# W1 fetched per tile into eight buffers, two tiles' W1 product over two banks, third batch's output projection ahead of half of the last v product

## The chip, the cores and the metric

The kernel runs on one core of a Trainium2 chip. The metric is the device time of one execution in microseconds (us), of which the median over the runs is taken. The engines are TensorE (PE, its weight loads shown as PEld), VectorE (DVE), ScalarE (ACT), GpSimd (POOL) and SyncE (SP), which here only issues DMAs.

## The reference, cut to what it computes

A pre-norm block: linear attention with 16 heads over 4 batches of 512 tokens, then a mixture of 8 experts with one expert per token. All tensors are float32, D = 128, F = 512.

```python
x = x + attn(layernorm(x))       # q, k through elu+1; out = (q kv / (q . sum k)) @ wo + bo
h = layernorm(x)                 # 2048 tokens of 128
probs = softmax(h @ Wr)          # 8 experts
e = argmax(probs); p = max(probs)
x = x + p * (gelu(h @ W1[e] + b1[e]) @ W2[e] + b2[e])
```

## The kernel before

**Attention, by batch.** A batch is J = 4 tiles of 128 tokens. For each batch PE transposes the normalised rows (`normalised_T`), multiplies them into q, k and v (`product_q`, `product_k`, `product_v`), forms k-transposed-v (`product_ks`), multiplies q by it (`product_nd`), transposes the scores (`scores_T`) and applies the output projection together with the router's columns (`product_o`). DVE and ACT do what lies between: `copy_v` and `copy_scT` on ACT move results out of PSUM, `head_blocks`, `inverse` and `attend` on DVE turn the products into scores, `residual`, `moments2`, `route`, `first_best` and `choose` give x1, its moments and the chosen expert. The four batches are skewed by one step: batch s's q, k, v run while batch s-1 is in its second half. Every engine's order is written out by hand, and an engine works strictly through its own list; semaphores tie the lists together.

**Routing.** `rank_sums(b)` and `counts(b)` on PE count tokens by expert. `slots(b)` on DVE turns that into a row of a DRAM table, `top_probability(b)` gives p, and POOL scatters the rows of the batch there, four indirect DMAs a batch (`scatter_rows`, line 344). The table is cut into SLOT_TILES = 23 tiles of 128 rows with one expert each. EARLY = 5 of them are known from the first three batches (`expert_a`, `start_a`, computed at lines 737 to 748, an experts' table and a table of start rows); the other 18 from all four (`expert_b`, `start_b`, lines 806 to 826, the "late chain").

**Expert loop.** For tile i: SP loads its rows (line 286 for the five early ones, line 294 for the late ones), DVE normalises them (`normal_rows`, hb), PE transposes (`slots_T`, line 1037), ACT copies (tT), PE multiplies by W1[e] in four chunks (`hidden`, line 1044), ACT applies gelu in four pieces (`gelu`, line 499), PE multiplies by W2[e] (`down`, line 1055), DVE adds the result to the row (`output_rows`, line 788) and POOL scatters it to the output (line 351). PE's order is `slots_T(i+2)`, `hidden(i+1)`, `down(i)`. All of W1 (2 MB) is loaded at the start into `w1_sb`; DVE copies the expert's 128 x 512 from there into one of four buffers `w1_st` (`stage_w1`, line 767), since an expert's number is read from a register.

`keep_warm(n)` issues n bf16 matmuls of 128 x 512 whose result is not used; `WARM_LAST` gives their numbers at five places around the last batch. SP's list after the opening loads is: wait for `start_a` and read five values into registers, wait for batches 0 to 2 to be in the table, five loads; wait for `start_b` and read 18 values, wait for batch 3, 18 loads.

Of the kernel before, what the change touches and what calls it, by code (L numbers as in the profile page):

```python
# [27 lines left out]
P = 128  # L28
# [4 lines left out]
WARM_LAST = (2, 6, 3, 8, 16)  # L33


def preln_linear_attention_moe(nc, x, wcat, bias, W1, b1, W2, b2, out):
# [12 lines left out]
    W1_RING = 4  # L49
# [16 lines left out]
    with ExitStack() as ctx:  # L66
# [10 lines left out]
        w1_sb = sb("w1_sb", [P, E, F])  # L77
# [120 lines left out]
        hid_ps = [bank(2), bank(3)]  # L198
        y_ps = [bank(5), bank(6)]
# [4 lines left out]
        b1_in, b2_in, w1_in, w2_in = sem("b1_in"), sem("b2_in"), sem("w1_in"), sem("w2_in")  # L204
# [30 lines left out]
        h_s, tT_mm, tT_s, w1_s = sem("h_s"), sem("tT_mm"), sem("tT_s"), sem("w1_s")  # L235
        hid_mm, hid_s, y_mm, xb_s, y_s = sem("hid_mm"), sem("hid_s"), sem("y_mm"), sem("xb_s"), sem("y_s")
# [23 lines left out]
        @block.sync  # L260
        def _(sp):
            for h in range(2):
                hs = slice(h * J // 2, (h + 1) * J // 2)
                sp.dma_start(x_sb[:, hs, :], x_v[0][:, hs, :]).then_inc(x0_in[h], 16)
            for b in range(1, B):
                sp.dma_start(x_sb[:, tiles(b), :], x_v[b]).then_inc(x_in[b], 16)
            sp.dma_start(b1_sb[:], b1).then_inc(b1_in, 16)
            for h in range(2):
                es = slice(h * E // 2, (h + 1) * E // 2)
                sp.dma_start(w1_sb[:, es, :], W1[es].rearrange("e d f -> d e f")).then_inc(w1_in, 16)  # L270
# [6 lines left out]
            sp.dma_start(rows_dram.rearrange("(r n) c -> r n c", n=REGION)[0:E, REGION - P:, :].rearrange("r p c -> p r c"),  # L277
                         pad_rows[:].unsqueeze(1).broadcast_to([P, E, ROW])).then_inc(pads_out, 16)


            sp.wait_ge(early_start, 1)
            at = tile_values(mybir.EngineType.SP, start_a, (E + 1) * REGION - P)
# [7 lines left out]
            at = tile_values(mybir.EngineType.SP, start_b, (E + 1) * REGION - P)  # L290
            sp.wait_ge(pads_out, 16)
            sp.wait_ge(rows_out[B - 1], 16 * J)
            for i in range(EARLY, SLOT_TILES):
                sp.dma_start(slot[:, i, :], rows_dram[bass.ds(at[i - EARLY], P), :]).then_inc(slot_in[i], 16)
            sp.wait_ge(y_out, 16 * SLOT_TILES)
# [111 lines left out]
        def _(act):  # L407
# [88 lines left out]
            def gelu(i):  # L496
                act.wait_ge(hid_mm, i + 1)
                for c in range(FC):
                    act.activation(hid[:, i % 2, c, :], hid_ps[i % 2][:, c * P:(c + 1) * P], ACT.Gelu,  # L499
# [18 lines left out]
        def _(dve):  # L518
# [198 lines left out]
            residual(B - 2)  # L717
            head_blocks(B - 1)
            moments2(B - 2)
# [44 lines left out]
            def stage_w1(i):  # L764
                if i >= W1_RING:
                    dve.wait_ge(hid_mm, i - W1_RING + 1)
                dve.tensor_copy(w1_st[:, i % W1_RING, :],  # L767
                                w1_sb[:].rearrange("p e f -> p (e f)")[:, bass.ds(expert[i] * F, F)]).then_inc(w1_s, 1)

# [21 lines left out]
            dve.wait_ge(w1_in, 32)  # L791
            for i in range(W1_RING):
                stage_w1(i)

            for i in range(W1_RING):
                normal_rows(i)
# [40 lines left out]
            for i in range(SLOT_TILES):  # L837
                if i + W1_RING == EARLY:
                    dve.wait_ge(late_expert, 1)
                if late_group(i + W1_RING):  # L840
                    expert += late_values(mybir.EngineType.DVE, i + W1_RING)
                if i + W1_RING < SLOT_TILES:
                    stage_w1(i + W1_RING)
                    normal_rows(i + W1_RING)
# [8 lines left out]
        def _(pe):  # L853
# [50 lines left out]
            def product_v(b):  # L904
# [5 lines left out]
                for j in range(J):  # L910
                    last = pe.matmul(v_ps[:, j, :], xnT[:, b * J + j, :], w_sb[:, WR:WR + DE], start=False,  # L911
                                     stop=j >= J - 2)
                last.then_inc(v_mm, 1)
# [85 lines left out]
            product_v(0)  # L999
# [3 lines left out]
            for s in range(1, B):  # L1003
# [9 lines left out]
                product_v(s)  # L1013
                product_o(s - 1)
            product_ks(B - 1)
# [22 lines left out]
            def hidden(i):  # L1038
                pe.wait_ge(tT_s, i + 1)
                pe.wait_ge(w1_s, i + 1)  # L1040
                if i >= 2:
                    pe.wait_ge(hid_s, (i - 1) * FC)
                for c in range(FC):
                    last = pe.matmul(hid_ps[i % 2][:, c * P:(c + 1) * P], w1_st[:, i % W1_RING, c * P:(c + 1) * P],  # L1044
                                     tT[:, i % RING, :], start=True, stop=True)
                last.then_inc(hid_mm, 1)

            def down(i):
                if i == 0:
                    pe.wait_ge(w2_in, 16 * FC)  # L1050
                pe.wait_ge(hid_s, (i + 1) * FC)
# [56 lines left out]
```

## Time and profile before

| | us |
|---|---|
| runs | 109.59, 110.69, 110.81 |
| median | 110.69 |
| the profiled execution | 109.37 |
| its span, first to last instruction | 107.6 |
| PE busy | 92.8 (86%) |
| DVE busy | 72.2 (67%) |
| ACT, POOL busy | 53.8, 54.7 |

The span is divided roughly like this: attention until about 52 us, the turn to the expert loop from 52 to 60 us, the expert loop from 60 to 102 us, and 5 us in which the last rows leave. Times in the rows below are counted from the span's start. Busy shares are averages over these parts, so each part is read by its own rows.

### The profile page before, as it was taken

The numbers are of one execution on the slowest core, as the hardware profiler recorded it, in microseconds if no ns is written. First come the engines' busy times: TensorE is split into PE (matmuls) and PEld (weight loads), VectorE is DVE, ScalarE is ACT, GpSimd is POOL, SyncE is SP. The second block draws the span as 40 slices with busy tenths as digits, with TensorE's granted clock in tenths as the row PEclk, the third lists the DMA queues.
The fourth block names the chain that finished last, engine by engine and source line by source line (L and its number), as shares of the span: only waits on it lengthen the run. The fifth ranks groups of instructions, "written<-read, shape, count | busy, mean of one in ns | idle before, by whom it ended". The sixth has DMA issues, their size and how long they took to land.

```text
span 107.6 us, 2548 instructions
## 1 busy us (share of the span) xinstructions
PE 92.8 (86%) x698; PEld 78.0 (72%) x700; DVE 72.2 (67%) x314; ACT 53.8 (50%) x176; POOL 54.7 (51%) x84
## 2 busy tenths in 40 slices
PE   4999989999999799495598999999999999999700
PEld 1344787898898685262347999999999999999500
DVE  5699551939779779777798869677675866834200
ACT  3142975683923721020505676776757667575400
POOL 4086883003069578575367137554636455463640
PEclk9999999999999999999999999999999999999996
DMA  2999999950001101011231146651010010101000
GB/s 64 367 281 400 347 292 288 329 121 0 0 22 42 47 27 50 25 50 50 52 102 50 31 117 154 170 136 51 18 37 27 22 40 9 33 24 31 0 0 0
DMA packets 12125, 10.52 MB, mean 98 GB/s; under 512 B 1472, under 2 KB 9920, under 8 KB 12112
## 3 DMA queue, kind: packets, MB, share of 16 engines
q1 hardware_dynamic: 10576, 7.88, 26.6%
q0 software_dynamic: 1248, 2.14, 6.0%
q10 hardware_dynamic: 288, 0.34, 0.9%
q8 instruction: 6, 0.10, 0.4%
q14 instruction: 7, 0.06, 0.2%
HBM read 7.68 MB, written 3.13 MB: 100 GB/s over the span
## 4 chain that ended last, share of the span: by engine, by line
PE 69%; DVE 9%; issue 6%; ACT 5%; DMA 3%; POOL 2%; POOLq 1%; SPq 0%; ACTq 0%
PE psum L1044 19%; PE psum L1055 19%; PE psum L986 6%; PE psum L928 4%; PE psum L879 4%; PE psum L911 4%; PE psum L946 3%; DMA x_sb<-in_x_dram 3%; DVE sc L601 3%; PE psum L937 2%; PE psum L891 2%; PE psum L1037 2%; DVE zed L597 2%; ACT xn L421 1%; DVE st L538 1%
## 5 line engine op out<-in xcount | busy, mean ns | idle before, releaser
L351 POOL DMA_INDIRECT out_dram<-slot x23 | 22.3, 969 | 22.3 <-DVE slot L788 21.0
L499 ACT ACTIVATE hid<-psum,b_sb 128x128 f32<-128x128 f32 x92 | 26.3, 370 | 13.9 <-PE psum L1044 13.3
L1055 PE MATMUL psum<-w_sb,hid 128*128 x184 | 24.5, 276 | 1.1 <-ACT hid L499 1.1
L1044 PE MATMUL psum<-tT,w_st 128*128 128x128 f32 x184 | 24.4, 276 | 0.3 <-ACT tT L494 0.3
L1055 PEld LDWEIGHTS psum<-w_sb,hid 128*128 128x128 f32 x184 | 22.4, 192 | 1.4 <-issue 1.4
L1044 PEld LDWEIGHTS psum<-tT,w_st 128*128 128x128 f32 x184 | 22.4, 192 | 0.5 <-ACT tT L494 0.5
L344 POOL DMA_INDIRECT routed_rows<-rows,slot_at x16 | 16.1, 1009 | 11.8 <-DVE rows L666 8.6
L788 DVE SCALAR_TENSOR_TENSOR slot<-psum,slot 128x128 f32<-128x128 f32 x23 | 8.1, 350 | 12.5 <-PE psum L1055 12.5
L986 PE MATMUL psum<-ones_bf 128*128 128x512 bf16 x47 | 14.2, 443 | 1.6 <-DVE ones_bf L519 1.5
L767 DVE COPY w_st<-w_sb 128x512 f32 x23 | 9.4, 421 | 1.4 <-issue 0.8
L986 PEld LDWEIGHTS psum<-ones_bf 128*128 128x128 bf16 x49 | 5.1, 109 | 6.8 <-issue 2.2
L774 DVE TENSOR_SCALAR hb<-slot 128x128 f32<-128x128 f32 x23 | 7.7, 352 | 0.7 <-DMA slot<-routed_rows 0.7
L778 DVE SCALAR_TENSOR_TENSOR slot<-b_sb,slot 128x128 f32<-128x128 f32 x23 | 8.0, 347 | 0.0
L494 ACT COPY tT<-psum 128x128 f32<-128x128 f32 x23 | 6.3, 280 | 2.9 <-PE psum L1037 2.9
L421 ACT ACTIVATE xn<-x_sb,nmr,rs 128x128 f32<-128x128 f32 x14 | 5.9, 486 | 2.2 <-POOL nmr L328 2.2
L337 POOL TENSOR_TENSOR rows<-ve,minus_half 128x4 f32<-128x4 f32 x4 | 4.2, 1050 | 3.8 <-DVE ve L622 3.7
L1037 PE MATMUL psum<-ident,hb 128*128 128x128 f32 x23 | 6.1, 273 | 0.0
L928 PEld LDWEIGHTS psum<-kvd,qT 128*128 128x128 f32 x32 | 4.4, 190 | 1.9 <-issue 1.9
L608 DVE TENSOR_TENSOR rows<-psum,x_sb 128x512 f32<-128x512 f32 x4 | 2.8, 692 | 3.8 <-PE psum L946 3.8
L879 PE MATMUL psum<-v_sb,k_sb 128*128 128x144 f32 x32 | 4.6, 288 | 0.4 <-issue 0.4
L937 PE MATMUL psum<-ident,sc 128*128 128x128 f32 x16 | 2.6, 286 | 2.5 <-DVE sc L601 2.5
L891 PE MATMUL psum<-xnT,w_sb 128*128 128x512 f32 x8 | 4.5, 646 | 0.2 <-ACT xnT L426 0.2
(157 smaller groups left out, 144.6 us busy)
## 6 DMA issues: line engine op xcount, KB each, us to landing
w_sb<-in_W_dram SPq DMA_DIRECT2D x2, 1024.0 KB, 8.6
w_sb<-in_W_dram SPq DMA_DIRECT2D x4, 512.0 KB, 9.9
slot<-routed_rows SPq DMA_DIRECT2D x23, 66.0 KB, 2.0
x_sb<-in_x_dram SPq DMA_DIRECT2D x3, 256.0 KB, 4.0
routed_rows<-pad_rows SPq DMA_DIRECT2D x1, 528.0 KB, 6.8
b_sb<-in_b_dram SPq DMA_DIRECT2D x1, 512.0 KB, 6.7
out_dram<-slot POOLq DMA_INDIRECT x23
w_sb<-in_wcat_dram ACTq DMA_DIRECT2D x1, 264.5 KB, 3.7
```

The lines of the kernel that those rows point to most:

```text
L344: pool.indirect_dma_start(out=rows_dram, out_offset=bass.IndirectOffsetOnAxis(ap=slot_at[:, t:t + 1].bitcast(U32), axis=0), in_=rows[:, t, ...
L351: pool.indirect_dma_start(out=out_flat, out_offset=bass.IndirectOffsetOnAxis(ap=slot[:, i, NUMBER:NUMBER + 1].bitcast(U32), axis=0), in_=s ...
L499: act.activation(hid[:, i % 2, c, :], hid_ps[i % 2][:, c * P:(c + 1) * P], ACT.Gelu, bias=b1_sb[:, bass.ds(expert[i] * FC + c, 1)]).then_i ...
L767: dve.tensor_copy(w1_st[:, i % W1_RING, :], w1_sb[:].rearrange("p e f -> p (e f)")[:, bass.ds(expert[i] * F, F)]).then_inc(w1_s, 1)
L778: dve.scalar_tensor_tensor(out=slot[:, i, xs], in0=b2_sb[:, bass.ds(expert[i] * D, D)], scalar=slot[:, i, PROB:PROB + 1], in1=slot[:, i, x ...
L788: dve.scalar_tensor_tensor(out=slot[:, i, xs], in0=y_ps[i % 2][:, 0:D], scalar=slot[:, i, PROB:PROB + 1], in1=slot[:, i, xs], op0=ALU.mult ...
L879: last = pe.matmul(ks_ps, k_sb[:, t, :], v_sb[:, t, E:VW], start=j == 0, stop=j == J - 1)
L928: last = pe.matmul(nd_ps[:, j, :], qT[:, b, j * P:(j + 1) * P], kvd[:, b, :], start=True, stop=True)
L986: pe.matmul(dst, ones_bf[:, 0:P], ones_bf[:], start=True, stop=True)
L1037: pe.transpose(tT_ps[i % 2][:, 0:P], hb[:, i % H_RING, :], ident[:]).then_inc(tT_mm, 1)
L1044: last = pe.matmul(hid_ps[i % 2][:, c * P:(c + 1) * P], w1_st[:, i % W1_RING, c * P:(c + 1) * P], tT[:, i % RING, :], start=True, stop=True)
L1055: last = pe.matmul(y_ps[i % 2][:, 0:D], hid[:, i % 2, c, :], w2_sb[c][:].rearrange("p e d -> p (e d)")[:, bass.ds(expert[i] * D, D)], star ...
```

## The change

It has four parts.

1. W1 isn't loaded whole. SP fetches W1 of tile i's expert (256 KB) straight into one of eight buffers `w1_st`: the first five after `expert_a` is known, the next three after `expert_b`, and each further one behind a slot load; from tile 8 on a fetch waits until the hidden product eight tiles back is done. DVE's `stage_w1` copies are gone.
2. For the first and the last tile (`ALONE`) two chunks of the W1 product go to a second PSUM bank, with a semaphore of their own after the first two, so that gelu of these can start then; `down` of these tiles waits for two pieces at a time.
3. In the last attention step PE does half of `product_v(3)`, then `product_o(2)`, then the other half. On DVE `moments2(2)` stands ahead of `head_blocks(3)`.
4. The last group of `keep_warm` has 6 matmuls in place of 16.

```diff
-WARM_LAST = (2, 6, 3, 8, 16)
+WARM_LAST = (2, 6, 3, 8, 6)
-    W1_RING = 4
+    W1_RING = 8
+    W1_AHEAD = 3
...
+        hid2_ps = bank(7)
+        ALONE = (0, SLOT_TILES - 1)
...
+            def fetch_w1(i):
+                if i >= W1_RING:
+                    sp.wait_ge(hid_mm, i - W1_RING + 1)
+                sp.dma_start(w1_st[:, i % W1_RING, :], w1_rows[bass.ds(expert[i] * D, D), :]).then_inc(w1_in[i], 16)
+            sp.wait_ge(early_expert, 1)
+            expert = list(tile_values(mybir.EngineType.SP, expert_a, E - 1))
+            for i in range(EARLY):
+                fetch_w1(i)
...
+            sp.wait_ge(late_expert, 1)
+            expert += tile_values(mybir.EngineType.SP, expert_b, E - 1)
+            for i in range(EARLY, EARLY + W1_AHEAD):
+                fetch_w1(i)
             sp.wait_ge(late_start, 1)
...
+                if i + W1_AHEAD < SLOT_TILES:
+                    fetch_w1(i + W1_AHEAD)
...
+            moments2(B - 2)
             head_blocks(B - 1)
-            moments2(B - 2)
...
-            dve.wait_ge(w1_in, 32)
-            for i in range(W1_RING):
-                stage_w1(i)
...
-                product_v(s)
+                bias_v(s)
+                ahead = J if s + 1 < B else J // 2
+                product_v(s, range(ahead))
                 product_o(s - 1)
+                if ahead < J:
+                    product_v(s, range(ahead, J))
...
+                    if i in ALONE and c == FC // 2 - 1:
+                        last.then_inc(half_mm, 1)
...
+                    if i in ALONE and c % (FC // 2) == 0:
+                        pe.wait_ge(hid_s, i * FC + c + FC // 2)
```

In the rows of order below, each is an instruction with its line, what it writes and reads, and the semaphores it waits for. First PE, in the last attention step, before: v product of batch 3 (line 911), output projection of batch 2 (942 to 946), ks (879), two warm matmuls (986), nd (928), six warm matmuls and the counts (981).

```order
L911 MATMUL psum<-w_sb,xnT 128x136 x4
L942 MATMUL psum<-bias_rows,sel 128x136 [waits scT_s]
L943 MATMUL psum<-bias_rows,sel 128x408
L946 MATMUL psum<-w_sb,scT 128x136 x4
L879 MATMUL psum<-v_sb,k_sb 128x144 [waits v_s,k_s]
L879 MATMUL psum<-v_sb,k_sb 128x144 x3
L986 MATMUL psum<-ones_bf 128x512 x2
L928 MATMUL psum<-kvd,qT 128x144 [waits x1_s,lg_s,sc_s,rkm_s,kvd_s,q_s]
L928 MATMUL psum<-kvd,qT 128x144 x3
L986 MATMUL psum<-ones_bf 128x512 x6
L981 MATMUL psum<-total,ones16 128x8 [waits total_s,rkm_s]
```

The same place in the changed kernel, where lines have shifted by 12 or 13 (923 is v, 955 to 959 the projection, 889 ks, 999 warm, 941 nd, 994 counts):

```order
L923 MATMUL psum<-w_sb,xnT 128x136 x2
L955 MATMUL psum<-bias_rows,sel 128x136 [waits scT_s]
L956 MATMUL psum<-bias_rows,sel 128x408
L959 MATMUL psum<-w_sb,scT 128x136 x4
L923 MATMUL psum<-w_sb,xnT 128x136 x2
L889 MATMUL psum<-v_sb,k_sb 128x144 [waits v_s,k_s]
L889 MATMUL psum<-v_sb,k_sb 128x144 x3
L999 MATMUL psum<-ones_bf 128x512 x2
L941 MATMUL psum<-kvd,qT 128x144 [waits x1_s,lg_s,sc_s,rkm_s,kvd_s,q_s]
L941 MATMUL psum<-kvd,qT 128x144 x3
L999 MATMUL psum<-ones_bf 128x512 x6
L994 MATMUL psum<-total,ones16 128x8 [waits total_s,rkm_s]
```

Two of the four v matmuls moved from ahead of the projection to behind it, directly ahead of ks, which waits for `v_s`, the copy of v.

Next SP between the early and the late slot loads, before:

```order
L286 ISA
L286 DMA slot<-routed_rows 128x132
L248 TENSOR_LOAD start_b [waits late_start]
L294 ISA [waits rows_out3,pads_out]
L294 DMA slot<-routed_rows 128x132
L294 ISA
L294 DMA slot<-routed_rows 128x132
```

And changed, from the last early slot load (297) on; line 251 reads a table into registers, 286 is `fetch_w1`, 309 a late slot load:

```order
L297 DMA slot<-routed_rows 128x132
L251 TENSOR_LOAD expert_b [waits late_expert]
L286 ISA
L286 DMA w1_st<-in_W1_dram 128x512
L286 ISA
L286 DMA w1_st<-in_W1_dram 128x512
L286 ISA
L286 DMA w1_st<-in_W1_dram 128x512
L251 TENSOR_LOAD start_b [waits late_start]
L309 ISA [waits rows_out3,pads_out]
L309 DMA slot<-routed_rows 128x132
L286 ISA [waits hid_mm]
```

A second register load and three fetches of W1 came in ahead of the first late slot load, and a fetch now stands behind each.

Last DVE before the loop, changed: the end of `top_probability(3)` (687), the first slots' rows (789) and the start of the late chain (817).

```order
L687 RECIPROCAL rows<-exsum 128x4 [waits exsum_s]
L789 TENSOR_SCALAR hb<-slot 128x128 [waits slot_in0]
L789 TENSOR_SCALAR hb<-slot 128x128 [waits slot_in1]
L789 TENSOR_SCALAR hb<-slot 128x128 [waits slot_in2]
L789 TENSOR_SCALAR hb<-slot 128x128 [waits slot_in3]
L817 TENSOR_SCALAR count_up<-psum 128x8 [waits cnt_mm]
```

Before, eight instructions stood between the first row here and the second: four register computations and four copies of W1 (line 767).

## Rows read from the trace of the kernel before

**Rows 1.** The chain of waits, two of 23 tiles' groups: start us, us, what.

```profile
64.51 0.89 PE psum L1044 x8
65.40 0.89 PE psum L1055 x8
```

**Rows 2.** Timeline, 37 to 41 us: start us, us, engine, line, tiles [idle before <-releaser].

```profile
37.16 0.57 ACT L443 COPY scT<-psum 128x512 f32<-128x512 f32 x1
...
37.80 0.61 ACT L439 COPY v_sb<-psum 128x544 f32<-128x544 f32 x1
...
39.15 0.69 DVE L608 TENSOR_TENSOR rows<-psum,x_sb 128x512 f32<-128x512 f32 x1 [0.58 <-PE psum L946]
...
40.13 0.31 DVE L593 TENSOR_TENSOR kvd<-psum,head_mask 128x144 f32<-128x144 f32 x1 [0.19 <-PE psum L879]
...
40.35 0.86 DVE L617 BATCH_NORM_STATS2 st<-rows 128x6 f32<-128x128 f32 x4
```

**Rows 3.** The chain of waits, 36 to 44 us.

```profile
36.78 0.98 PE psum L911 x8
...
39.11 0.98 PE psum L879 x8
...
41.76 1.29 PE psum L986 x6
```

**Rows 4.** Timeline, 42 to 58 us.

```profile
42.76 0.21 DVE L649 TENSOR_REDUCE total<-onehot 128x8 f16<-128x32 f16 x1
...
49.16 0.97 POOL L344 DMA_INDIRECT routed_rows<-rows,slot_at  x1 [0.30 <-issue]
...
53.66 1.43 DVE L767 COPY w_st<-w_sb 128x512 f32 x4
...
55.01 1.11 DVE L774 TENSOR_SCALAR hb<-slot 128x128 f32<-128x128 f32 x4
...
56.04 0.16 DVE L806 TENSOR_SCALAR count_up<-psum 128x8 int32<-128x8 f32 x1
...
57.17 0.28 DVE L813 TENSOR_REDUCE expert_b<-past 128x18 int32<-128x126 f32 x1
```

**Rows 5.** Register loads on the DMA queue's engine SP: ns min/median/max, start us.

```profile
L248 SPq TENSOR_LOAD <-start_a x1: 737/737/737, 47.3 to 47.3; - x1
...
L248 SPq TENSOR_LOAD <-start_b x1: 1453/1453/1453, 59.6 to 59.6; - x1
```

**Rows 6.** DMA issues of lines 286 and 294, in order of time.

```profile
51.69 2.45 SPq L286 DMA_DIRECT2D slot<-routed_rows  x5
61.28 9.90 SPq L294 DMA_DIRECT2D slot<-routed_rows  x18
```

**Rows 7.** DMAs of lines 266, 286 and 344: issue ns, landing us.

```profile
L266 SPq DMA_DIRECT2D x_sb<-in_x_dram x3: 423/432/432, 1.7 to 2.6; - x3
...
DMA to landing us min/median/max: 1.8/2.1/2.7
...
DMA to landing us min/median/max: 2.3/2.3/3.7
```

**Rows 8.** Timeline, 59 to 65 us.

```profile
59.45 1.15 PE L1055 MATMUL psum<-w_sb,hid 128*128 x8 [0.54 <-ACT hid L499]
...
63.25 0.35 DVE L774 TENSOR_SCALAR hb<-slot 128x128 f32<-128x128 f32 x1 [0.65 <-DMA slot<-routed_rows]
...
64.23 0.27 PE L1037 MATMUL psum<-ident,hb 128*128 128x128 f32 x1
```

**Rows 9.** Timeline, 100 to 104 us.

```profile
100.83 1.15 PE L1055 MATMUL psum<-w_sb,hid 128*128 x8 [0.52 <-ACT hid L499]
...
103.17 0.97 POOL L351 DMA_INDIRECT out_dram<-slot  x1 [0.71 <-issue]
```

**Rows 10.** Two stretches: after the five engines PEclk, DMA share, GB/s.

```profile
8.00:10.00 2.00, 1.75 (x6) 1.05 (x5) 2.00 (x18) 0.59 (x1) 1.26 (x3) 1.00 1.03 395
51.00:52.00 1.00, 0.00 (x0) 0.00 (x0) 0.84 (x5) 0.00 (x0) 0.93 (x1) 1.00 0.00 0
```

More of the change, by code:

```diff
@@ L203, in preln_linear_attention_moe @@
         w_in, bias_in_s = sem("w_in"), sem("bias_in_s")
-        b1_in, b2_in, w1_in, w2_in = sem("b1_in"), sem("b2_in"), sem("w1_in"), sem("w2_in")
+        b1_in, b2_in, w2_in = sem("b1_in"), sem("b2_in"), sem("w2_in")
+        w1_in = [sem(f"w1_in{i}") for i in range(SLOT_TILES)]
         pool_set, ident_s, half_s, sel_s, step_s = sem("pool_set"), sem("ident_s"), sem("half_s"), sem("sel_s"), sem("step_s")
@@ L496, in gelu @@
             def gelu(i):
-                act.wait_ge(hid_mm, i + 1)
                 for c in range(FC):
-                    act.activation(hid[:, i % 2, c, :], hid_ps[i % 2][:, c * P:(c + 1) * P], ACT.Gelu,
+                    src = hid2_ps if i in ALONE and c >= FC // 2 else hid_ps[i % 2]
+                    if i in ALONE and c == 0:
+                        act.wait_ge(half_mm, 1 + ALONE.index(i))
+                    elif c == (FC // 2 if i in ALONE else 0):
+                        act.wait_ge(hid_mm, i + 1)
+                    act.activation(hid[:, i % 2, c, :], src[:, c * P:(c + 1) * P], ACT.Gelu,
                                    bias=b1_sb[:, bass.ds(expert[i] * FC + c, 1)]).then_inc(hid_s, 1)
@@ L789, in output_rows @@
                                          in1=slot[:, i, xs], op0=ALU.mult, op1=ALU.add).then_inc(y_s, 1)
-            dve.wait_ge(w1_in, 32)
-            for i in range(W1_RING):
-                stage_w1(i)
-            for i in range(W1_RING):
+            for i in range(H_RING):
                 normal_rows(i)
@@ L837, in _ @@
             for i in range(SLOT_TILES):
-                if i + W1_RING == EARLY:
+                if i + 1 == EARLY:
                     dve.wait_ge(late_expert, 1)
[L840 to L844, printed above, removed]
+                if late_group(i + 1):
+                    expert += late_values(mybir.EngineType.DVE, i + 1)
+                if i + H_RING < SLOT_TILES:
+                    normal_rows(i + H_RING)
                 if i + 1 < SLOT_TILES:
@@ L909, in product_v @@
                 pe.matmul(v_ps[:, J - 1, :], sel[:, 2, :], bias_rows[:, 0:DE], start=True, stop=False)
-                for j in range(J):
+            def product_v(b, js):
+                for j in js:
                     last = pe.matmul(v_ps[:, j, :], xnT[:, b * J + j, :], w_sb[:, WR:WR + DE], start=False,
                                      stop=j >= J - 2)
-                last.then_inc(v_mm, 1)
+                if j == J - 1:
+                    last.then_inc(v_mm, 1)
             def product_nd(b):
@@ L998, in _ @@
             normalised_T(1)
-            product_v(0)
+            bias_v(0)
+            product_v(0, range(J))
             pe.matmul(wor_ps, woT[:], w_sb[:, WR:WR + E], start=True, stop=True).then_inc(wor_mm, 1)
@@ L1050, in down @@
                     pe.wait_ge(w2_in, 16 * FC)
-                pe.wait_ge(hid_s, (i + 1) * FC)
+                if i not in ALONE:
+                    pe.wait_ge(hid_s, (i + 1) * FC)
                 if i >= 2:
```

27 lines of the change are left out of this document (10 added, 17 removed).

## The prediction

> **What bounds the kernel now.** I read the chain of waits first, then the timeline around the places that the change touches. From some 60 to 102 us the chain is nothing but PE: a tile's W1 product takes 0.89 us, its W2 product 0.89 [rows 1], with 0.11 for the transpose between, so 1.89 us a tile for 23 tiles. The W1 copies that leave DVE are no part of this, as DVE has idle time in every tile. So the loop's body can't get shorter; what can move is where it starts, whether something holds it up, and its last tile.
>
> Ahead of the loop the chain changes hands. Up to 41.8 us it is mostly PE: v of batch 3 from 36.78, the projection, ks from 39.11, nd, six warm matmuls from 41.76 for 1.29 us, and directly behind them, at 43.1, the counts of batch 2 [rows 3]. DVE had the counts' input ready at 42.97 (42.76 + 0.21) [rows 4], so two things end there together: the warm matmuls at 43.05 and DVE's choice at 42.97. From 43.5 to 56 us DVE is the slowest engine, with hardly a gap; its slots(2) waits for PE's rank sums and stands ahead of the scores of batch 3, so whatever delays those rank sums delays everything that follows in batches 2 and 3. The third thing to see is at 63.25: DVE waits 0.65 us for the rows of tile 5, the first late slot, whose load SP issued at 61.28 [rows 6, 8]. PE needs that tile at 64.23 [rows 8], and the rows are normalised at 63.60 (63.25 + 0.35). The late rows are thus 0.6 us ahead of PE; whatever I gain at the loop's start beyond 0.6 us is lost again at tile 5 unless they come earlier too.
>
> **The third batch's projection ahead of half of v.** Its use depends on what the projection waits for. The copy of the transposed scores on ACT runs from 37.16 to 37.73, directly after other work of ACT, and the copy of v starts at 37.80, when v ends [rows 2]. v runs 0.98 us from 36.78, to 37.76 [rows 3]. So before, v ended and the scores were ready at the same moment. With half of v in front PE arrives 0.49 us earlier and waits for the copy: the projection starts and ends as before, and `residual(2)` still starts at 39.15 [rows 2]. The other half of v now follows the projection, 39.11 to 39.60, so v is complete 1.84 us later than at 37.76. Behind it: the copy of v 0.61 us (to 40.25), ks 0.98 (from 40.30 to 41.28), and `head_blocks(3)` at 41.32 in place of 40.13 [rows 2, 3], a delay of 1.19 us. nd and the six warm matmuls follow on PE with no slack, and the counts go from 43.1 to 44.3.
>
> The move of `moments2(2)` fits into that hole. The moments start at 39.87 in place of 40.35 [rows 2] and are over at about 41.3, when ks arrives, so they cost and give nothing: `choose(2)` still ends at about 43.0. DVE then waits for the rank sums, which it did not to speak of before. I count **+1.2 us** on everything that follows: prob(2), scores of batch 3, the scatters of batches 2 and 3. What stands against it: the 1.2 would be less if ACT had the scores' copy done earlier, which no row gives.
>
> **W1 by DMA: the early side.** The four copies ahead of the loop go: 1.43 us of DVE from 53.66 [rows 4]. With the 1.2 delay DVE would reach `normal_rows(0)` at 53.72 + 1.2 = 54.9 against 55.01. But the rows must be there. The early slot loads were issued from 51.69 [rows 6], as soon as the last scatter of batch 2, at 49.16 [rows 4], had landed 2.3 us later [rows 7]. That moves to 52.9. SP has to be through with a load of five registers, five fetches and another load by then: 0.74 + 3.0 + 0.74 [rows 5], from the moment `expert_a` exists, which is before `start_a` (47.3 + 1.2 at most); that ends by 53.0 at the latest, a tie. For a fetch I take 0.6 us of SP: a slot load takes 9.90/18 = 0.55 [rows 6], and the x loads, which have the fetch's size and shape, follow each other at (2.6 - 1.7)/2 = 0.45, with 0.43 of it the issue, and no register [rows 7]; ends 0.45 and 0.65. The fourth early slot is issued 1.6 us after the first, at 54.5, and lands 2.1 later [rows 7], at 56.6. DVE normalises it and begins the late chain at 56.85, where it was 56.04 [rows 4]: **+0.8 us** for `expert_b`, which goes from 57.45 to 58.25. The gain of the four copies is gone, since the rows take their place.
>
> **The late side.** SP now does in a row, after `expert_b`: a load of 18 registers 1.45 [rows 5], about 0.2 until the first issue (as before from 59.6 + 1.45 to 61.28 [rows 5, 6]), three fetches 1.8, the load of `start_b` 1.45, 0.2 again. From 58.3 this gives 63.4 for the first late slot load against 61.28: **+2.1 us**. The last scatter of batch 3 lands at about 62 and is not what ends this wait. The slot lands 1.97 later (61.28 to 63.25), DVE takes 0.35, and PE transposes tile 5 at about 65.8 against 64.23 [rows 8]: **+1.6 us**, since 0.6 of slack is used up. After it a slot and a fetch take SP 1.15 us a tile against PE's 1.89, and a fetch has eight tiles of room, so nothing more is lost; 256 KB in 1.89 us is 139 GB/s, far from the 395 that the opening moved [rows 10].
>
> **First tile and fewer warm matmuls.** Ten of 1.29/6 = 0.22 us [rows 3], 2.2 us of PE, go, and `down(0)` no longer waits 0.54 us for gelu [rows 8]. With the rows of tile 1 at about 56.1 the loop's first W2 product would start near 58.5 against 59.45, 0.95 earlier. All of it is swallowed by the wait at tile 5: PE comes there at 63.3 and stands until 65.8. These two edits are worth nothing here.
>
> **Last tile.** `down(22)` waited 0.52 us for gelu [rows 9]; with gelu starting after half of the product this wait goes. The last scatter starts at 103.17 after 0.71 us of idle, and two scatters can't follow each other closer than 0.30 us [rows 4, 9]: of 0.52 us it gains 0.71 - 0.30 = **-0.4 us**.
>
> **Sum.** +1.6 - 0.4 = +1.2 us. Against the profiled execution of 109.37 this is 110.6; the median of the runs, 110.69, lies 1.3 above that execution, so on its scale I say **111.9 us**. A change of 1%, 1.1 us, is about what a measurement of this kernel can tell from none; this forecast lies on that bound. Its own range follows from the fetch (three times 0.15 either way) and the landing of the slots (1.8 to 2.7 [rows 7]): 111.2 to 112.7.
>
> **Rivals.** (1) *The late rows do not hold PE up, and it gets faster.* If SP's late part were short enough, tile 5 would be ready at 63.3 and the kernel would have its gains at both ends: -0.95 - 0.4 = -1.35, so 109.3. This needs the first late load issued at 61.0, before even the old time, with 4.7 us of new serial work since 58.3 against 1.7 since 59.6. The point from which it decides is `expert_b` at 56. I give 0.05.
> (2) *The half v costs nothing*, because the scores' copy is earlier or the rank sums aren't what DVE waits for. Then rows are issued at 51.7, `expert_b` is ready at about 57.2 as DVE has the 1.43 back, the first late load goes at 62.3, +1.0; less 0.6 of slack and 0.4 at the end, 0.0: 110.7, and to 111.1 with a slow fetch. For it: one chain of four short steps carries the whole 1.2. Chance 0.19.
> (3) *W1's fetches get in the way of the rows.* Five fetches, 1.3 MB, are issued while the last scatters of batch 2 run. One scatter landed in 3.7 us where the median is 2.3 [rows 7]; if the last one of batch 2 and then the slots do so, `expert_b` moves by 0.6 to 1.4 and the time is 112.5 to 113.3. Against it: there are no bulk transfers beside scatters in this trace, so no row shows the collision. Chance 0.17.
> The Trainium skill, "DMA: Bandwidth & Descriptors", section "Queues, rings and completion order", says that each DMA engine takes turns between queues a packet at a time, and that a completion's signal lands only after the earlier writes of that engine in all its queues. By this rule a scatter's signal would come behind what W1 has in flight, which at the opening's 395 GB/s [rows 10] is an estimated 0.66 us for one fetch: 112.5 and not 111.9. No run here shows it as yet.
> (4) *PE's clock falls* in the longer idle times. Between 51 and 52 us PE does nothing and the granted clock is 1.00, the 2.4 GHz level [rows 10]; the wait at tile 5 would last 2.5 us, more than this stretch shows. If it fell to 1.2 GHz, a tile would cost 1.9 us more, 113.8 for one tile. Chance 0.05.
>
> **Chances and range.** Forecast 0.54, rivals 0.05, 0.19, 0.17, 0.05. The bound of +1% is at 111.8, so somewhat over half of the forecast (0.31) and rivals 3 and 4 are slower: 0.53. Within 1%: 0.23 + 0.19 = 0.42. Faster 0.05. The range from 110.6 to 113.3 leaves out rivals 1 and 4 and the thin ends.
>
> **What the profile after would show.** Counts of batch 2 at about 44.3 and DVE idle before `slots(2)`; PE idle some 0.5 us ahead of the third projection; the projection itself where it was; early slot loads from 52.9; the first late slot load at 63.4; PE waiting some 2.5 us for tile 5; no wait of PE ahead of the last `down`. I would be wrong above all if SP's two loads and three fetches took much less than 4.7 us, or if the projection did start earlier.

## The result and the profile after

The changed kernel is slower: 115.21 us median (113.42 to 116.57, 10 runs) against 109.95 (109.22 to 111.06, 10 runs), ratio 1.0376 with the interval 1.0316 to 1.0436. Executions more than 1.5% above the fastest one of their kernel are left out of this ratio and of those below, so the ratios aren't quotients of the medians. The prediction said +1.1%, with 110.6 to 113.3 as its range. The profiled execution took 113.03 us, 3.7 more than that of before.

The page of the changed kernel: span, busy time, granted clock in 40 slices, and the chain by engine.

```profile
span 111.2 us, 2550 instructions
...
PE 92.7 (83%) x688; PEld 78.2 (70%) x690; DVE 64.4 (58%) x291; ACT 53.9 (48%) x176; POOL 54.6 (49%) x84
...
PEclk9999999999999999999755999999999999999995
...
PE 49%; DMA 11%; DVE 9%; issue 9%; POOL 6%; SPq 5%; ACT 5%; POOLq 2%; DVEq 0%; ACTq 0%
```

DMA is now 11% and SP 5% of the chain, POOL 6%; before they were 3%, nothing and 2%. And the clock, 9 or more in all slices but the last before, is 7, 5 and 5 tenths from 54 to 61 us.

The last attention step, as in [rows 2] and [rows 3] (timeline, 37 to 45 us; L460 is the scores' copy, L955 the projection's first matmul, L923 the second half of v, L629 the residual, L456 the copy of v, L614 `head_blocks(3)`, L994 the counts):

```profile
37.08 0.56 ACT L460 COPY scT<-psum 128x512 f32<-128x512 f32 x1
...
37.70 0.23 PE L955 MATMUL psum<-bias_rows,sel 128*128 128x136 bf16 x1 [0.47 <-ACT scT L460]
...
38.87 0.63 PE L923 MATMUL psum<-w_sb,xnT 128*128 128x136 f32 x4
39.06 0.69 DVE L629 TENSOR_TENSOR rows<-psum,x_sb 128x512 f32<-128x512 f32 x1 [0.58 <-PE psum L959]
...
39.53 0.61 ACT L456 COPY v_sb<-psum 128x544 f32<-128x544 f32 x1 [1.89 <-PE psum L923]
...
41.54 0.31 DVE L614 TENSOR_TENSOR kvd<-psum,head_mask 128x144 f32<-128x144 f32 x1 [0.34 <-PE psum L889]
...
44.30 0.22 PE L994 MATMUL psum<-total,ones 128*128 128x8 f16 x3
```

PE waits 0.47 us for the scores' copy, the residual is at 39.06 (39.15 before), v's copy starts at 39.53 in place of 37.80, `head_blocks(3)` is at 41.54 in place of 40.13, and the counts are at 44.30 in place of 43.1.

From there to the late chain (timeline; L361 is the last scatter of batch 2, L297 the early slot loads, L789 the first slot's rows normalised, L817 the start of the late chain, L824 `expert_b`; compare [rows 4] and [rows 6]):

```profile
50.31 0.97 POOL L361 DMA_INDIRECT routed_rows<-rows,slot_at  x1 [0.30 <-issue]
...
54.75 2.40 SPq L297 DMA_DIRECT2D slot<-routed_rows  x5
...
56.53 0.34 DVE L789 TENSOR_SCALAR hb<-slot 128x128 f32<-128x128 f32 x1 [1.63 <-DMA slot<-routed_rows]
...
58.58 0.16 DVE L817 TENSOR_SCALAR count_up<-psum 128x8 int32<-128x8 f32 x1
...
59.72 0.28 DVE L824 TENSOR_REDUCE expert_b<-past 128x18 int32<-128x126 f32 x1
```

The scatter is 1.15 us later than before (49.16), the slot loads 3.06 (51.69). This is the new part. The chain of waits tells what lies between, and what follows up to tile 5 (start us, us, what):

```profile
50.31 4.21 DMA routed_rows<-rows,slot_at
...
54.75 0.33 SPq L297
...
56.30 2.00 DMA slot<-routed_rows
...
60.03 1.54 SPq L251
...
61.75 0.33 SPq L286
...
63.19 1.40 SPq L251
...
64.83 2.73 DMA slot<-routed_rows
...
67.64 0.36 DVE hb L789
...
68.13 0.30 PE psum L1055
```

The scatter takes 4.21 us to land, where it was 2.3 [rows 7]. SP's late list goes from 60.03 to 64.83: two register loads and three fetches. The first late slot lands after 2.73 us and PE transposes tile 5 at 68.13, where it was 64.23 [rows 8]. SP's register loads (durations in ns, start us) against [rows 5]:

```profile
L251 SPq TENSOR_LOAD <-start_a x1: 537/537/537, 51.3 to 51.3; - x1
...
L251 SPq TENSOR_LOAD <-expert_b x1: 1541/1541/1541, 60.0 to 60.0; - x1
L251 SPq TENSOR_LOAD <-start_b x1: 1402/1402/1402, 63.2 to 63.2; - x1
```

The loop's end as in [rows 9] (timeline; L1079 with both last W2 products in one row of 16 passes, L368 the last two scatters):

```profile
103.24 1.95 PE L1079 MATMUL psum<-w_sb,hid 128*128 x16
...
105.48 0.97 POOL L368 DMA_INDIRECT out_dram<-slot  x1 [0.82 <-DVE slot L803]
106.75 0.97 POOL L368 DMA_INDIRECT out_dram<-slot  x1 [0.30 <-issue]
```

The wait of PE ahead of the last W2 product is gone, and the last scatter follows the one before it after 0.30 us. From tile 5's transpose to the last scatter it is 38.62 us, 38.94 before: 0.3 gained.

### The profile page after: what moved, and what is told of

Its sections match the earlier page's. It is cut to its first block, busy times and chain, and to the rows that moved or that the text cites. A ratio compares the mean times of both kernels' runs of the same rounds, so it can differ in the third digit from the quotient of the medians.

```text
span 111.2 us, 2550 instructions
## 1 busy us (share of the span) xinstructions
PE 92.7 (83%) x688; PEld 78.2 (70%) x690; DVE 64.4 (58%) x291; ACT 53.9 (48%) x176; POOL 54.6 (49%) x84
## 4 chain that ended last, share of the span: by engine, by line
PE 49%; DMA 11%; DVE 9%; issue 9%; POOL 6%; SPq 5%; ACT 5%; POOLq 2%; DVEq 0%; ACTq 0%
PE psum L1063 15%; PE psum L1079 15%; DMA slot<-routed_rows 4%; DMA routed_rows<-rows,slot_at 4%; POOL routed_rows L361 4%; PE psum L889 3%; PE psum L941 3%; DMA x_sb<-in_x_dram 3%; SPq L251 3%; PE psum L923 2%; PE psum L1055 2%; PE psum L959 2%; PE psum L901 2%; PE psum L999 2%; POOLq L67 1%
## 5 line engine op out<-in xcount | busy, mean ns | idle before, releaser
L368 POOL DMA_INDIRECT out_dram<-slot x23 | 22.3, 970 | 24.8 <-DVE slot L803 22.4
L1063 PE MATMUL psum<-tT,w_st 128*128 128x128 f32 x184 | 25.8, 286 | 0.0
L1079 PE MATMUL psum<-w_sb,hid 128*128 x184 | 24.1, 275 | 0.0
L1063 PEld LDWEIGHTS psum<-tT,w_st 128*128 128x128 f32 x184 | 23.7, 202 | 0.1
L361 POOL DMA_INDIRECT routed_rows<-rows,slot_at x16 | 16.1, 1005 | 13.1 <-DVE rows L687 9.7
L1079 PEld LDWEIGHTS psum<-w_sb,hid 128*128 128x128 f32 x184 | 22.3, 192 | 0.0
L999 PE MATMUL psum<-ones_bf 128*128 128x512 bf16 x37 | 12.4, 471 | 1.6 <-DVE ones_bf L540 1.5
L789 DVE TENSOR_SCALAR hb<-slot 128x128 f32<-128x128 f32 x23 | 8.2, 355 | 8.0 <-DMA slot<-routed_rows 7.6
L1055 PE MATMUL psum<-ident,hb 128*128 128x128 f32 x23 | 6.9, 298 | 2.8 <-DVE hb L789 2.8
L999 PEld LDWEIGHTS psum<-ones_bf 128*128 128x128 bf16 x39 | 4.2, 114 | 5.9 <-issue 2.7
L793 DVE SCALAR_TENSOR_TENSOR slot<-b_sb,slot 128x128 f32<-128x128 f32 x23 | 8.0, 347 | 0.3 <-issue 0.3
L1055 PEld LDWEIGHTS psum<-ident,hb 128*128 128x128 f32 x23 | 3.5, 150 | 4.2 <-issue 2.2
L889 PEld LDWEIGHTS psum<-v_sb,k_sb 128*128 128x128 f32 x32 | 4.1, 190 | 1.4 <-issue 1.4
L629 DVE TENSOR_TENSOR rows<-psum,x_sb 128x512 f32<-128x512 f32 x4 | 2.8, 692 | 3.8 <-PE psum L959 3.8
L923 PE MATMUL psum<-w_sb,xnT 128*128 128x136 f32 x32 | 4.7, 286 | 0.0
```

Source lines behind the costliest of these rows:

```text
L361: pool.indirect_dma_start(out=rows_dram, out_offset=bass.IndirectOffsetOnAxis(ap=slot_at[:, t:t + 1].bitcast(U32), axis=0), in_=rows[:, t, ...
L368: pool.indirect_dma_start(out=out_flat, out_offset=bass.IndirectOffsetOnAxis(ap=slot[:, i, NUMBER:NUMBER + 1].bitcast(U32), axis=0), in_=s ...
L789: dve.tensor_scalar(hb[:, i % H_RING, :], slot[:, i, xs], slot[:, i, MEAN:MEAN + 1], slot[:, i, SCALE:SCALE + 1], ALU.subtract, ALU.mult). ...
L793: dve.scalar_tensor_tensor(out=slot[:, i, xs], in0=b2_sb[:, bass.ds(expert[i] * D, D)], scalar=slot[:, i, PROB:PROB + 1], in1=slot[:, i, x ...
L889: last = pe.matmul(ks_ps, k_sb[:, t, :], v_sb[:, t, E:VW], start=j == 0, stop=j == J - 1)
L999: pe.matmul(dst, ones_bf[:, 0:P], ones_bf[:], start=True, stop=True)
```

## The experiments

Each ratio is to the kernel before on the same chip.

**1. The five early fetches alone,** into buffers that nobody reads.

```diff
+            sp.wait_ge(early_expert, 1)
+            expert = list(tile_values(mybir.EngineType.SP, expert_a, E - 1))
+            for i in range(EARLY):
+                sp.dma_start(w1_spare[:, i, :], w1_rows[bass.ds(expert[i] * D, D), :]).then_inc(spare_in, 16)
             sp.wait_ge(early_start, 1)
```

> The kernel before with one thing added: SP reads the early experts' numbers and fetches W1 for the five early tiles (5 x 256 KB) into spare buffers that nobody reads, in the place where the changed kernel does it. Theory, W1 in the way of the rows: the last scatter of batch 2, which landed in 2.3 us, lands in 3.5 to 4.3 as in the changed kernel (4.2), the early slot loads go from 51.7 to about 53.5, the late ones from 61.3 to about 62.8, and the kernel is 0.9 to 1.4 us slower. Rival, the fetches are free and the scatter was late for the sake of something else in the changed kernel: scatter 2.3 us, kernel within 0.3 us of before.

Measured: 1.0116 (1.0038 to 1.0195). SP's issues (L287 the fetches, L293 the early slot loads, L301 the late ones), and under them the last scatter of batch 2 with its landing:

```profile
48.04 2.48 SPq L287 DMA_DIRECT2D w_spare<-in_W_dram  x5
54.15 2.40 SPq L293 DMA_DIRECT2D slot<-routed_rows  x5
63.65 2.63 SPq L301 DMA_DIRECT2D slot<-routed_rows  x4
```

```profile
L352 POOL DMA_INDIRECT routed_rows<-rows,slot_at x1: 972/972/972, 49.6 to 49.6; - x1
...
DMA to landing us min/median/max: 4.3/4.3/4.3
```

Nothing else of the change is in this kernel, nobody waits for the fetches, and the scatter lands in 4.3 us in place of 2.3, the slot loads go 2.5 us late. Between 51 and 52 us, where the DMA engines did nothing before [rows 10], they are busy all the time and move 319 GB/s (the last three numbers are granted clock, DMA share and GB/s):

```profile
51.00:52.00 1.00, 0.00 (x0) 0.00 (x0) 0.89 (x8) 0.00 (x0) 0.47 (x1) 1.00 1.03 319
```

So it is the transfers in flight that hold the scatter's completion back. PE reached tile 5 at 66.50 in place of 64.23, and the granted clock was 0.5 for about three microseconds at the loop's start here too, with all 16 warm matmuls; how much of the delay at tile 5 is the clock's isn't separated. The late loads went at 63.65, later than the 62.8 that was expected.

**2. The changed kernel with v whole.**

```diff
-                ahead = J if s + 1 < B else J // 2
+                ahead = J
-            moments2(B - 2)
             head_blocks(B - 1)
+            moments2(B - 2)
```

> The changed kernel with v of batch 3 whole again ahead of the projection, and head_blocks(3) ahead of moments2(2). Theory, the halved v delays the rank sums by 1.2 us and everything behind them: the counts of batch 2 go back from 44.3 to 43.1 and the kernel is 1.0 to 1.3 us faster than the changed one, at about +2.4 us over before. Rival, the rows' landing and SP's late list hide it: faster than the changed one by less than 0.4 us.

Measured: 1.0424 (1.0281 to 1.0568), the profiled execution 113.02. The theory missed. The counts are back at 42.8 and the last scatter of batch 2 at 48.86, 1.45 us earlier, but the scatter now lands after 5.2 us and the slot loads go at 54.27, 0.5 earlier than in the changed kernel: the fetches start 1.45 earlier as well, and the scatter still comes in their midst. In the changed kernel the halved v hides behind the fetches: PE transposes tile 5 at 68.09, against 68.13. The granted clock was at 0.50 from 46 to 49 us in this execution, and the scatters of batch 3 start only 0.7 us earlier than in the changed kernel (58.92 against 59.66 for the last).

**3. Two fetches ahead of the early slot loads, three behind.**

```diff
-            for i in range(EARLY):
+            for i in range(2):
                 fetch_w1(i)
...
+            for i in range(2, EARLY):
+                fetch_w1(i)
```

> The changed kernel with only tiles 0 and 1 fetched ahead of the early slot loads and tiles 2 to 4 behind them. Theory, W1 in the way of the rows: with 0.5 MB in place of 1.3 MB in flight the last scatter of batch 2 lands in 2.3 to 2.8 us (4.2 in the changed kernel), the early slot loads go from 54.75 to about 53, and the kernel is 1.2 to 2 us faster than the changed one. Rival, the scatters are late whatever is in flight: no change. A second way to miss: the three fetches now run beside the slot loads and these land later than 3 us.

Measured: 114.38 us median against 110.98, the profiled execution 113.84; there is no ratio with an interval for this run, so its time decides nothing. The first half of the theory held: landing 2.83 us, slot loads at 53.41. The second did not: the third of the late fetches took SP 1.05 us to issue where 0.33 is usual, the first late slot load went at 65.02 against 64.83, PE waited 3.1 us for tile 5, and behind this wait the clock stood at 0.5 for three microseconds inside the loop.

**4. Sixteen warm matmuls in the changed kernel** (`WARM_LAST` ending in 16).

> The changed kernel with 16 warm matmuls in the last group in place of 6. In the changed kernel the granted clock is 0.5 from 54 to 60.5 us. Theory, the wait for tile 5 hides all that happens at the loop's start: the clock stays at 1.00, PE waits longer for tile 5 (3.5 to 4.5 us in place of 2.0), and the time is that of the changed kernel within 0.4 us. Rival, the lower clock is part of the loss: 1 us or more faster than the changed kernel.

Measured: 1.0394 (1.0262 to 1.0526), not told apart from the changed kernel. PE's transpose of tile 5 (timeline, with the idle time ahead of it):

```profile
69.61 0.30 PE L1055 MATMUL psum<-ident,hb 128*128 128x128 f32 x1 [3.52 <-DVE hb L789]
```

A wait of 3.5 us, as the theory had it, and the clock, 1.00 at the loop's start, fell to 0.5 behind it, from 70.5 to 73.5. Only the wait and the clock behind it are read from this execution, which took 116.11 us.

**5. The halved v alone** in the kernel before (the three edits of PE and the swap on DVE).

> The kernel before with only the halved v of batch 3 and moments2(2) ahead of head_blocks(3). Theory: the projection waits for the scores' copy and isn't earlier; the counts of batch 2 go from 43.1 to 44.3, all of the routing of batches 2 and 3 follows 1.2 us later, and as tile 5's rows have 0.6 us of slack and the loop's start moves with DVE, the kernel is 0.9 to 1.3 us slower. Rival: the projection is earlier by up to 0.5 us and the kernel is as before or faster.

Measured: 1.0104 (1.0049 to 1.0158), as expected. The scatter of batch 2 landed as before (2.6 us from its start to the slot loads' first issue), so here nothing hides the delay. In this execution the counts stand at 44.73, the clock was at 0.50 from 49 to 52 us, and PE comes to tile 5 when its rows do, 2.25 us later than before (64.23). That is more than the 1.1 us that the runs lose; how much of it is the clock's isn't separated.

```profile
66.48 0.30 PE L1045 MATMUL psum<-ident,hb 128*128 128x128 f32 x1 [0.15 <-DVE hb L774]
```

**6. Six warm matmuls alone,** and **7. the two banks alone.**

> The kernel before with 6 warm matmuls in the last group in place of 16. PE then is free at 54 and waits for DVE: the first transpose starts about 55.4 in place of 56.07, the loop starts 0.6 us earlier, and tile 5's rows have just that slack, so 0.3 to 0.7 us faster if the clock stays at 1.00. Rival: with less work ahead of the loop the granted clock falls to 0.5 for some us at the loop's start more often than before, and the kernel is 1 to 2 us slower in most of its executions.

> The kernel before with only the first and the last tile's W1 product over two banks. Theory: the wait of PE for gelu at the last tile (0.52 us) and at the first (0.54 us) both go; at the end this is worth 0.4 us, since two scatters stand 1.27 us apart, and at the start 0.5 us, which the 0.6 us of slack at tile 5 just lets through: 0.7 to 0.9 us faster. Rival: the gain at the start is lost at tile 5 and only 0.4 us stays.

Measured: 0.9928 (0.9882 to 0.9974) and 0.9921 (0.9874 to 0.9968), both a little faster. With six warm matmuls PE has 1.3 us of idle time ahead of the loop's first transposes. They start at 56.29 in the profiled execution, not earlier than before (56.07) and not at the expected 55.4: it took 110.75 us, and the clock was at about 0.5 from 48 to 51 us and from 58 to 61 us. In experiment 10, with the clock at 1.00, the same transposes start at 55.29. The rival, a clock that falls more often, is thus seen in one execution, but the runs as a whole got faster. With two banks PE has to wait 0.5 us for tile 5, so a part of the gain at the start is lost there:

```profile
56.29 0.68 PE L1037 MATMUL psum<-ident,hb 128*128 128x128 f32 x2 [1.33 <-DVE hb L774]
```

```profile
64.03 0.30 PE L1043 MATMUL psum<-ident,hb 128*128 128x128 f32 x1 [0.51 <-DVE hb L780]
```

Of these two edits the prediction said that they are worth nothing where tile 5's rows are late; here, where they are not, they are worth 0.8 us each.

**8. The changed kernel with the late rows first:** `start_b` and the loads of tiles 5 to 7, then `expert_b` and the fetches.

> The changed kernel with SP's late list turned round: the table of start rows and the loads of tiles 5 to 7 first, then the experts' table and the fetches of W1 5 to 7. Theory, SP's list is part of the loss: the first late slot load goes at about 62.2, where the scatter of batch 3 has landed (64.8 in the changed kernel), the wait of PE for tile 5's rows goes, and the fetch of W1 5, now at about 65.3 and landing about 68.3, is what PE waits for next: 1.3 to 2 us faster than the changed kernel. Rival: it gains nothing, as the fetch is then late by all that the rows are earlier.

Measured: 1.0534 (1.0437 to 1.0631), worse than the changed kernel. `start_b` is ready so late that its load begins at 63.6; the first late slot load goes at 65.21, no earlier. The load of tile 8's rows came at 71.87, behind another register load and six fetches, landed after 4.9 us, and PE waited 2.5 us more there. I had taken `start_b` to be ready when `expert_b` is; it is 2 us behind.

**9. The late list alone** in the kernel before, with all its fetches going into spare buffers.

```diff
+            sp.wait_ge(late_expert, 1)
+            expert = list(tile_values(mybir.EngineType.SP, expert_b, E - 1))
+            for i in range(EARLY, EARLY + 3):
+                fetch_spare(i)
             sp.wait_ge(late_start, 1)
...
+                if i + 3 < SLOT_TILES:
+                    fetch_spare(i + 3)
```

> The kernel before with only SP's late list of the changed kernel: the experts' table, three fetches of W1 ahead of the table of start rows, and one fetch behind each slot load, all into spare buffers that nobody reads. In the changed kernel 4.8 us pass from the experts' table to the first late slot load. Theory, this list alone costs: the first late slot load goes at 62.3 in place of 61.3 and lands 0.5 us slower beside the fetches, DVE and PE wait for tile 5, and after 0.6 us of slack the kernel is 0.7 to 1.3 us slower. Rival: the late list only matters once the early side is late, and alone it costs less than 0.3 us.

Measured: 1.0148 (1.0098 to 1.0197), 1.6 us, a little more than expected. L298 are the fetches, L309 the first late slot load, L793 its rows normalised:

```profile
59.45 1.39 SPq L298 DMA_DIRECT2D w_spare<-in_W_dram  x3
...
62.62 0.33 SPq L309 DMA_DIRECT2D slot<-routed_rows  x1
...
66.20 0.35 DVE L793 TENSOR_SCALAR hb<-slot 128x128 f32<-128x128 f32 x1 [1.54 <-DMA slot<-routed_rows]
```

The load goes at 62.6, 0.3 later than worked out, and takes 3.6 us to land beside the fetches. It isn't SP's list alone that sets its time. SP is through with the table at 62.3, and the chain of waits leads to the last scatter of batch 3: it starts at 58.91 and lands 3.49 us later, at 62.40, where 2.3 us is usual. So this experiment prices the list together with its traffic, not the register loads by themselves. At the loop's start the clock was 0.5 in this execution, so PE itself came late to tile 5 and waited 0.24 us only.

**10. Both small gains together,** with `start_b` read in two pieces.

```diff
+            at = list(tile_values(mybir.EngineType.SP, start_b, (E + 1) * REGION - P, slice(0, 4)))
...
+                if i == EARLY + 4:
+                    at += tile_values(mybir.EngineType.SP, start_b, (E + 1) * REGION - P, slice(4, LATE))
```

> The kernel before with the two banks, 6 warm matmuls in place of 16, and the table of start rows read in two pieces (4 values ahead of the first four late loads, 14 behind them). Theory: the loop could start 1.2 us earlier, tile 5's rows are loaded as soon as the last scatter of batch 3 has landed, 0.4 us earlier than before, so 1.0 us is gained at tile 5 and 0.4 at the end: 1.2 to 1.5 us faster than before. Rival: the gains at the start overlap on the slack of tile 5 and the total is that of the two banks alone, 0.8 us.

Measured: 0.9940 (0.9905 to 0.9975). The rival holds: no more than either alone. The first late load goes at 60.93, the rows are ready at 63.7, and PE waits 1 us for them:

```profile
60.93 4.92 SPq L298 DMA_DIRECT2D slot<-routed_rows  x6
...
63.36 0.35 DVE L782 TENSOR_SCALAR hb<-slot 128x128 f32<-128x128 f32 x1 [0.93 <-DMA slot<-routed_rows]
...
63.85 0.30 PE L1045 MATMUL psum<-ident,hb 128*128 128x128 f32 x1 [0.98 <-DVE hb L782]
```

So the rows of tile 5 stand at 63.6 to 63.9 whatever PE does (before, experiments 7 and 10), and that is the bound on this part of the kernel. The first late load can't go much earlier: it goes 0.2 us after the last scatter of batch 3, started at 58.42, has landed, 2.30 us later.

**11. The fetches behind the early slot loads,** same amount as in experiment 1.

> The kernel before with the same five fetches into spare buffers as in the first experiment, but issued behind the five early slot loads instead of ahead of them. Theory, it is the place and not the amount that costs: the last scatter of batch 2 lands in 2.3 us, the early slot loads go at 51.7, and what the fetches still cost is a scatter of batch 3 or a late slot landing some tenths later: within 0.4 us of before, where the first experiment lost 1.3. Rival, the traffic costs wherever it is: 1 us or more slower.

Measured: 1.0070 (1.0035 to 1.0106), between the two. The early slot loads go at 51.92 and the scatter lands as before, so the place matters; the first late slot load is at 61.86, 0.6 later, and PE's transpose of tile 5 at 64.80, 0.6 later too. The chain leads to the last scatter of batch 3, which landed after 2.85 us: a smaller collision, one batch later.

**12. The changed kernel mended** at three places: v whole, two fetches ahead, and the tables read in pieces so that the late loads aren't behind them.

> The changed kernel with its three costs mended: v of batch 3 whole, two fetches ahead of the early slot loads and three behind them, and SP's late list reading 3 experts and 3 start rows ahead of the first late slot load and the rest behind it, six slots ahead of the loop. W1 still comes by tile and DVE still copies nothing. Theory, the three places make up the loss: the counts of batch 2 at 43.1, the first late slot load within 1 us of 61.3, and a time within 1 us of before, where the changed kernel lost 4.1. Rival, the traffic itself, 4 MB more or less beside scatters and slot loads, costs 2 us or more however it is placed.

Measured: 1.0493 (1.0436 to 1.0549). The theory that the three places are all of it fell. The late list is out of the way as planned, but the last scatter of batch 3, started at 59.44, now lands beside six fetches, and the second pieces of the register loads take three microseconds (min, median, max of two, in ns):

```profile
59.44 3.27 DMA routed_rows<-rows,slot_at
...
62.92 2.37 DMA slot<-routed_rows
```

```profile
L251 SPq TENSOR_LOAD <-expert_b x2: 685/1930/3174, 57.8 to 69.4; - x2
L251 SPq TENSOR_LOAD <-start_b x2: 676/1876/3075, 61.4 to 64.3; - x2
```

PE waited 3.1 us for tile 5, the clock was at 0.5 from about 66.5 to 70 us, and PE waited 1.1 us once more at 76.6. Up to tile 5 the mending did work: PE transposes it at 65.88, 2.25 us earlier than in the changed kernel. But from there to the end it is 46.2 us, where the changed kernel's first profile has 43.1. Rearranging the fetches moves the collision to the next scatter. The rival, that the traffic costs 2 us or more however it is placed, isn't refuted by any run of the changed kernel; in the kernel before, 18 of the 23 fetches cost 1.6 us (experiment 9), and the five early ones, placed behind the slot loads, 0.8 us (experiment 11).

**13 to 15. Three more profiled executions of the changed kernel.**

> The changed kernel itself, one more profiled execution. Its profiled execution took 113.0 us where the median of its runs is 115.2. Theory: in a typical execution PE waits 3 us or more for tile 5 and the granted clock falls to 0.5 in the loop behind that wait, as in three of the experiments, which costs 1 to 2 us that the first profile doesn't show. Rival: the rows of the table or the scatters land later still, and the clock has no part.

> The same again, to see how much the landing of the last scatter of batch 2 (4.2 us in the first profile, 5.1 and 5.2 in two experiments) and of the first late slot vary. Theory: a time over 115 goes with a landing over 5 us or a clock of 0.5 within the loop; under 114 with neither.

> The changed kernel a third time. Theory and rival as for the second look: a time over 115 us with a landing over 5 us or the lower clock within the loop, or neither.

Measured, beside the first profile:

| | first | 13 | 14 | 15 |
|---|---|---|---|---|
| time, us | 113.03 | 115.86 | 114.14 | 113.50 |
| span | 111.2 | 114.0 | 112.3 | 111.8 |
| start of the last scatter of batch 2 to first slot load | 4.44 | 4.99 | 4.98 | 5.03 |
| tile 5's transpose | 68.13 | 69.35 | 69.22 | 68.69 |
| from there to the end | 43.1 | 44.7 | 43.1 | 43.1 |

Two of them, PE at tile 5 (timeline), first 13, then 14, and for 13 the stretches behind it (after the five engines the granted clock):

```profile
69.35 0.40 PE L1055 MATMUL psum<-ident,hb 128*128 128x128 f32 x1 [2.69 <-DVE hb L789]
```

```profile
69.22 0.30 PE L1055 MATMUL psum<-ident,hb 128*128 128x128 f32 x1 [2.54 <-DVE hb L789]
```

```profile
69.00:70.00 1.00, 0.65 (x3) 0.68 (x4) 1.00 (x5) 0.21 (x1) 0.00 (x0) 0.71 0.72 233
70.00:72.00 2.00, 2.00 (x12) 2.00 (x11) 1.11 (x4) 0.40 (x3) 1.17 (x2) 0.50 0.96 280
```

Both theory and rival have a part. The rows came 0.6 to 1.2 us later than in the first profile in all three; the last scatter of batch 2 landed after 4.8 us in each. And in 13 the clock fell to the 1.2 GHz level behind a wait of 2.7 us; everything from tile 5 to the end then took 1.6 us more. Experiment 3, with such a fall, has 44.5 us for the same stretch. In 14 the wait was 2.5 us and the clock stayed. That such falls make up the upper part of the runs' spread, 113.4 to 116.6 us, is likely but not shown.

## Why the prediction was wrong, step by step

**The halved v: right alone, covered in the sum.** Counts predicted at 44.3, measured 44.30; the projection waited for the scores' copy and was no earlier. Two equal digits are luck: in the eight profiles with the halved v the counts stand at 44.1 to 44.7, in the nine with v whole at 42.8 to 43.7. Alone it costs 1.04% (experiment 5), 1.1 us for 1.2. In the changed kernel it adds nothing that the runs can tell, since the fetches cover it: the ratio is 1.0424 without it and 1.0376 with it (experiment 2).

**The early side: here the prediction failed.** The step was "the last scatter of batch 2 had landed 2.3 us later ... That moves to 52.9". It took 4.2 us, and the slot loads went at 54.75. I had the collision as the third rival, with 0.17 and a price of 0.6 to 1.4 us; it costs 1.9 us in the first profile and 2.5 in the three others, more than the top of that price. My argument against it, that no row of before shows it, was no argument: before has no bulk transfer beside a scatter, so its rows could not bear on it. Experiment 1 shows it with nothing else changed, experiment 3 that less in flight means a shorter landing (2.83), and over all kernels the time from the scatter's start to the first slot load sorts by what lies ahead:

| fetches of W1 ahead of the slot loads | scatter's start to first slot load, us |
|---|---|
| none (before, 5, 6, 7, 9, 10, 11) | 2.53, 2.58, 2.58, 2.71, 2.53, 2.54, 2.56 |
| two (3, 12) | 3.05, 2.91 |
| five (1, after, 8, 13 to 15, 4, 2) | 4.53, 4.44, 4.94, 4.98 to 5.03, 5.36, 5.41 |

The Trainium skill, "DMA: Bandwidth & Descriptors", section "Queues, rings and completion order", says that a DMA engine takes turns by the packet and that a completion comes only after that engine's earlier writes in all queues. The traces agree with its direction. The estimate of 0.66 us that I worked out from it took one fetch, where five were issued within 2.5 us: five would make 3.3 us and two 1.3, and 1.9 to 2.9 were measured behind five and 0.4 to 0.5 behind two.

**SP's late list: right in kind, its size smaller.** Predicted 5.15 us from `expert_b` (58.25) to the first late load (63.4), measured 4.83 (60.00 to 64.83): the fetches were issued in 0.5 us each, not 0.6. But the slot then landed in 2.73 us where I took 1.97 from before, again beside fetches (1.82 to 3.22 in the three others). In the kernel before, the list with its traffic costs 1.5% (experiment 9).

**First tile and warm matmuls: right.** They were swallowed by the wait at tile 5. Predicted 2.5 us of wait, measured 2.0 in the first profile, where the low clock had already made PE late, and 2.1 to 2.7 in the others.

**Last tile: the size.** -0.4 predicted, -0.3 measured.

**The clock: a rival that is part of the answer.** I gave it 0.05. It fell in all four profiles of the changed kernel: at the loop's start, where the wait at tile 5 hides it, and in execution 13 and experiments 3, 4 and 12 behind the wait itself. There the stretch from tile 5 to the end is 1.4 us (experiment 3) to 1.6 us (execution 13) longer. I had taken one idle stretch at clock 1.00 to mean that such idle times are harmless.

In sums: to tile 5 the prediction had +1.6 us and the first profile has +3.9, of which 1.9 is the scatter's landing and 0.8 the slot's, less 0.3 on the list. These terms follow the changed kernel's own chain and can't be taken back one by one: without the 1.2 us of the halved v it is no faster (experiment 2). What stays open is why the scatter lands in 4.2 us in one execution and in 4.8 in three others, and when exactly the clock falls; the wait of PE was 3.2 us in experiment 2 and no fall followed.

## What to carry to other kernels

A transfer that nobody waits for isn't free if a small transfer that somebody waits for is in flight beside it: ask which completions fall into the time of the bulk, and price them above what a quiet trace shows. A step taken off a busy engine is worth only what the next arrival allows; here what was gained ahead of tile 5 beyond some 0.6 us of slack ended at its rows. When a table is read into registers by the engine that issues the loads, it is part of the path, and so is everything queued between.

## What was not expected of the hardware

- An indirect scatter of 128 rows of 528 bytes landed in 2.3 us in a quiet stretch and in 4.2 to 5.2 us with five transfers of 256 KB issued ahead of it or beside it from another queue (the changed kernel 4.2 and three times 4.8, experiment 1 4.3, experiment 2 5.2).
- A register load of one of the late tables took SP 1.4 to 1.5 us; in experiment 12 the second piece alone, with fetches in flight, took 3.1 and 3.2 us.
- The granted clock fell to the 1.2 GHz level at the loop's start in the kernel before too, once fetches were added (0.50 from 55 to 57 us in experiment 1, from 54 to 57 in experiment 9, both with 16 warm matmuls), and between 46 and 52 us in the profiles of experiments 2, 5, 6 and 12. In the profile of before it was 1.00 in both places. What brings the fall on isn't shown.
- The issue of a 256 KB fetch took SP 0.33 us in most cases, but 1.05 us for the third late fetch in experiment 3 and 1.63 us in experiment 4. What decides it isn't shown.
